# Reordering the per-batch steps of a software-pipelined cross-attention loop

### Which function is being tuned?

```python
# cross-attention, per batch b: queries layernorm(x), keys = values = ctx
qh = q.reshape(b * h, d // h, m)            # the 128 rows of a batch are the heads' channels, 16 per head
kh = k.reshape(b * h, d // h, -1)
vh = v.reshape(b * h, c // h, -1)
qk = jnp.einsum('bdm,bdn->bmn', qh, kh) * scale
ret = jnp.einsum('bmn,bcn->bcm', softmax(qk), vh)
x = x + ret.reshape(b, c, m)

# experts, over all tokens, on layernorm(x)
probs = jax.nn.softmax(x @ gate_w)                      # 64 experts
topk_w, topk_idx = lax.top_k(probs, 8)
topk_w = topk_w / jnp.sum(topk_w, axis=-1, keepdims=True)
# each token's 8 experts: silu(x @ gw) * (x @ uw) @ dw, weighted, summed,
# plus a shared expert behind a sigmoid gate
```

### What does the change do?

Only places in the lists move; no instruction is added or dropped and no shape changes. In the table, b is the batch whose work it is.

| work of batch b | engine | before: step, unit | after: step, unit |
|---|---|---|---|
| values product, two halves | PE | b + 1, 2 and 4 | the same |
| turn of the values | PE | b + 2, 1 | b + 1, 7 |
| division | DVE | b + 2, 4 | b + 2, 1 |
| turn back | PE | b + 2, 6, behind the turn of the context | b + 2, 2, ahead of the first half of the values product of batch b + 1 |
| residual, statistics | DVE | b + 2, 7 | b + 2, 3 |
| layernorm, three parts | DVE | b + 3, 0, 1, 3 | b + 2, 4, 6, 7 |
| row | ACT | b + 3, 4 | b + 3, 0 |
| turn of the row | PE | b + 3, 6 | b + 3, 1 |
| keep it | ACT | b + 3, 7 | b + 3, 2 |
| logits | PE | b + 4, 0 | b + 3, 3 |
| keep them | ACT | b + 4, 1 | b + 3, 4 |
| choice | DVE | b + 4, 2 | b + 3, 5 |
| rank | PE | b + 4, 4 | b + 3, 7 |
| slots | DVE | b + 4, 5 | b + 4, 0 |

The last batches' steps behind the loop are reduced by what the loop now takes in.

```diff
@@ -1663,32 +1663,29 @@
                         cross_shift_transposes(pe, i + 1)
                     if i + 2 < B:
                         cross_max_scores(pe, i + 2, u)
-                    if u == 0 and 0 <= i - 4 < LATE:
-                        route_logits(pe, i - 4)
-                    if u == 1 and 0 <= i - 2 < B:
-                        turn_values(i - 2)
+                    if u == 2 and 0 <= i - 2:
+                        turn_back(i - 2)
                     if u in (2, 4) and 0 <= i - 1 < B:
                         values(i - 1, u // 2 - 1)
                     if u == 6:
                         ctx_transposes(i)
-                    if u == 6 and 0 <= i - 2 < B:
-                        turn_back(i - 2)
-                    if (i, u) == (3, 1):
+                    if (i, u) == (3, 0):
                         route_counting(pe)
-                    if u == 4 and 0 <= i - 4 < LATE:
-                        route_rank(pe, i - 4)
-                    if u == 6 and 0 <= i - 3 < LATE:
+                    if u == 1 and 0 <= i - 3:
                         route_turn(pe, i - 3)
-            route_logits(pe, 12)
-            turn_values(B - 2)
+                    if u == 3 and 0 <= i - 3:
+                        route_logits(pe, i - 3)
+                    if u == 7 and 0 <= i - 1:
+                        turn_values(i - 1)
+                    if u == 7 and 0 <= i - 3:
+                        route_rank(pe, i - 3)
+            route_turn(pe, 13)
             values(B - 1, 0)
             values(B - 1, 1)
-            route_rank(pe, 12)
-            route_turn(pe, 13)
             route_logits(pe, 13)
             turn_back(B - 2)
+            route_rank(pe, 13)
             turn_values(B - 1)
-            route_rank(pe, 13)
             route_turn(pe, 14)
             turn_back(B - 1)
             route_logits(pe, 14)
@@ -1740,19 +1737,18 @@
                         query(4)
                     if u == 4 and i + 5 < B:
                         query(i + 5)
-                    if u == 7 and 0 <= i - 3 < LATE:
-                        route_keep_turned(act, i - 3)
                     if u == 7:
                         keep_values(i)
                     if u == 6 and 0 <= i - 1 < B:
                         keep_pv(i - 1)
-                    if u == 1 and 0 <= i - 4 < LATE:
-                        route_keep(act, i - 4)
-                    if u == 4 and 0 <= i - 3 < LATE:
+                    if u == 0 and 0 <= i - 3:
                         route_row(act, i - 3)
-            route_keep(act, 12)
+                    if u == 2 and 0 <= i - 3:
+                        route_keep_turned(act, i - 3)
+                    if u == 4 and 0 <= i - 3:
+                        route_keep(act, i - 3)
+            route_row(act, 13)
             keep_pv(B - 1)
-            route_row(act, 13)
             route_keep_turned(act, 13)
             route_keep(act, 13)
             route_exps(act, 0)
@@ -1803,33 +1799,30 @@
                 for u in range(XH):
                     if i + 2 < B:
                         cross_reduce_max(dve, i + 2, u)
-                    if i >= 3 and u in (0, 1, 3):
-                        ln_part(dve, i - 3, (0, 1, None, 2)[u])
-                    if u == 4 and 0 <= i - 2 < B:
+                    if i >= 2 and u in (4, 6, 7):
+                        ln_part(dve, i - 2, {4: 0, 6: 1, 7: 2}[u])
+                    if u == 1 and 0 <= i - 2:
                         normalised(i - 2)
-                    if u == 7 and 0 <= i - 2 < B:
+                    if u == 3 and 0 <= i - 2:
                         residual(i - 2)
-                    if (i, u) == (2, 3):
+                        next_stats(i - 2)
+                    if (i, u) == (2, 2):
                         count_masks(dve)
-                    if (i, u) == (3, 2):
+                    if (i, u) == (3, 0):
                         count_keep(dve)
-                    if u == 2 and 0 <= i - 4 < LATE:
-                        route_choose(dve, i - 4)
-                    if u == 5 and 0 <= i - 4 < LATE:
+                    if u == 5 and 0 <= i - 3:
+                        route_choose(dve, i - 3)
+                    if u == 0 and 0 <= i - 4:
                         route_slots(dve, i - 4)
-                    if u == 7 and 0 <= i - 2 < B:
-                        next_stats(i - 2)
-            route_choose(dve, 12)
-            ln_one(dve, B - 3)
+            route_slots(dve, 12)
             route_maxima(dve, 0)
             normalised(B - 2)
-            route_slots(dve, 12)
             residual(B - 2)
             next_stats(B - 2)
+            route_choose(dve, 13)
             ln_one(dve, B - 2)
-            route_choose(dve, 13)
+            route_slots(dve, 13)
             normalised(B - 1)
-            route_slots(dve, 13)
             residual(B - 1)
             next_stats(B - 1)
             ln_one(dve, B - 1)
```

### What does the profiler show before the change?

How to read it: one execution, slowest core, us unless ns; L and a number is a source line. 1 busy time by engine, 2 the same in 40 slices (tenths; PEclk the granted TensorE clock), 3 DMA queues, 4 the chain that set the end, 5 groups by cost and what they waited for, 6 DMA issues and landing times.

```text
span 888.9 us, 20049 instructions
## 1 busy us (share of the span) xinstructions
PE 818.3 (92%) x6317; PEld 644.1 (72%) x6317; DVE 630.6 (71%) x1858; ACT 519.6 (58%) x1101; POOL 494.4 (56%) x721
## 2 busy tenths in 40 slices
PE   4987999999999999997988888649999999999998
PEld 3766777777777777775665665427999999999665
DVE  6856687777878878778989998673382355555765
ACT  1432767676676666755766656464766665565321
POOL 3686667667566688510067777673000166666771
PEclk9995999999999999999999999856999999999899
DMA  6210111321222212136778885756788799999731
GB/s 163 70 32 4 53 54 53 89 86 55 61 85 62 87 51 62 25 89 155 208 222 265 251 251 173 249 176 213 213 239 248 223 309 308 321 316 320 236 112 52
DMA packets 126036, 138.65 MB, mean 156 GB/s; under 512 B 25318, under 2 KB 111910, under 8 KB 125934
## 3 DMA queue, kind: packets, MB, share of 16 engines
q1 hardware_dynamic: 89390, 81.79, 32.9%
q0 software_dynamic: 11520, 31.47, 11.1%
q10 hardware_dynamic: 25024, 24.12, 7.8%
HBM read 76.34 MB, written 60.83 MB: 154 GB/s over the span
## 4 chain that ended last, share of the span: by engine, by line
PE 68%; DVE 22%; issue 3%; DMA 2%; POOL 2%; ACT 1%; SPq 1%; DVEq 0%; ACTq 0%; POOLq 0%
PE bank L2397 6%; DVE xmax L1543 6%; PE bank L2422 6%; PE bank L2376 4%; PE bank L772 4%; PE bank L2218 3%; PE bank L774 3%; PE bank L2419 3%; PE bank L724 3%; PE bank L2394 3%; PE bank L801 3%; PE bank L713 2%; PE bank L805 2%; PE bank L2198 2%; PE bank L431 2%
## 5 line engine op out<-in xcount | busy, mean ns | idle before, releaser
L2587 POOL DMA_INDIRECT got_rows<-ys,slot_idx x120 | 115.5, 963 | 145.5 <-DMA ys<-xn 99.6
L962 ACT ACTIVATE probs<-bank 128x512 f32<-128x512 f32 x192 | 113.8, 604 | 85.2 <-PE bank L774 48.1
L1858 POOL DMA_INDIRECT xs<-xrow,slot_idx x120 | 115.8, 965 | 43.4 <-issue 28.9
L1710 ACT ACTIVATE probs<-bank 128x512 f32<-128x512 f32 x128 | 74.2, 596 | 44.1 <-PE bank L1610 42.8
L1543 DVE TENSOR_REDUCE xmax<-bank 128x2 f32<-128x512 f32 x128 | 85.7, 683 | 9.4 <-PE bank L1533 8.7
L772 PE MATMUL bank<-query,keys 128*128 128x256 f32 x256 | 82.5, 346 | 0.5 <-ACT probs L962 0.4
L1085 DVE TENSOR_REDUCE blockmax<-bank 128x32 f32<-128x512 f32 x96 | 63.2, 687 | 26.6 <-PE bank L724 26.6
L2672 DVE SCALAR_TENSOR_TENSOR X<-got_rows,left,X 128x256 f32<-128x256 f32 x120 | 57.9, 482 | 6.4 <-DVE X L2672 0.5
L1610 PE MATMUL bank<-query_x,keys_x 114*128 114x512 f32 x128 | 57.5, 455 | 2.8 <-DMA query_x<-xshift 2.3
L1533 PE MATMUL bank<-keys_x,query_x 112*128 112x256 f32 x256 | 56.1, 303 | 4.0 <-DVE xmax L1543 3.1
L2530 DVE TENSOR_TENSOR xrow<-owner,bank 128x256 f32<-128x256 f32 x60 | 25.3, 421 | 47.2 <-ACT owner L2477 30.0
(11 more groups left out here) (411 smaller groups left out, 2413.6 us busy)
## 6 DMA issues: line engine op xcount, KB each, us to landing
ys<-y_tile ACTq DMA_DIRECT2D x62, 256.0 KB
xs<-zero_b SPq DMA_DIRECT2D x16, 512.0 KB, 3.2
up_res<-in_w_up SPq DMA_DIRECT2D x16, 512.0 KB
ys<-xn ACTq DMA_DIRECT2D x30, 256.0 KB
keys_x<-key_rows_x SPq DMA_DIRECT2D x32, 192.0 KB
ctx_in<-in_ctx SPq DMA_DIRECT2D x32, 128.0 KB, 2.4
key_rows_x<-ctx_hi SPq DMA_DIRECT2D x256, 16.0 KB, 1.5
query_x<-xq_rows_hi SPq DMA_DIRECT2D x64, 64.0 KB
```

The source lines that it names most:

```text
L962: nc.scalar.activation(probs[:, u, :], SCORE[u % 2][:], ACT.Exp, scale=SCALE)\
L1710: nc.scalar.activation(probs4[b % 2][:, u, :], XSCORE[n % 2][:], ACT.Exp, scale=XSCALE)\
L1858: nc.gpsimd.indirect_dma_start(out=xs, out_offset=bass.IndirectOffsetOnAxis(ap=slot_idx[:, r, k:k + 1], axis=0), in_=xrow[r % XROW_RING], ...
L2587: nc.gpsimd.indirect_dma_start(out=got_rows[:, g % GOT_RING, :], out_offset=None, in_=ys[0:T * (E + 8 * r + 8), :], in_offset=bass.Indirec ...
```

### How fast was the old version?

| | |
|---|---|
| median of 3 runs | 889.09 us (887.45 to 891.78) |
| the profiled execution: its time, its span | 890.74 us, 888.9 us |
| busy share of the span, PE / DVE / ACT / POOL | 92% / 71% / 58% / 56% |
| granted TensorE clock, mean of the span | 0.954 |
| 448.6 to 534.0 us (85.4 us inside the cross loop): busy PE / DVE / ACT / POOL | 75.15 / 77.29 / 56.58 / 65.05 us |
| the same stretch: granted TensorE clock | 1.00 |
| 562 to 583 us (behind the loop): busy PE / DVE, clock | 11.70 / 13.90 of 21.00 us, 0.69 |

### What was predicted before the run?

The prediction took VectorE to set the loop's pace, busy nine tenths of a step of about 10.65 us. It summed 889.1 + 10.5 (loop idle time) - 2.5 (added work and end together) = 897 us, range 889.5 to 903.

### Did it help?

The kernel now needs 3.2% more time.

The changed kernel takes 919.18 us (median of 4 runs, 917.92 to 919.46), the kernel before 890.13 us: slower by the ratio 1.0315 (95% interval 1.0281 to 1.0348). The profiled execution has a span of 917.3 us, against 888.9 us.

What follows compares the result with a forecast made beforehand.

Steps and rivals of the forecast that it cites:

- the wait for the division: TensorE's turn back in unit 2 waits for unit 1's division, with half a values product (1.00 us) behind it before the next score.
- the wait for the slots one unit earlier: At the turn of the row, now in unit 1: claimed to be followed by enough VectorE work, with no loss counted.
- the term of 0.95 us a step: Steps 3 to 13: VectorE idles about 1.4 us instead of 0.47, adding about 0.95 us in each of 11 steps, 10.5 us.
- One layernorm and one choice more: Steps 2 to 13, where VectorE is the limit: this extra work was to cost about 2.5 us.
- the end: Behind the loop, batch 12's choice and batch 13's layernorm go, 3.6 us, not saved whole; with the added work -1 to -3 us.
- the 3.6 us that the chain's rows gave: Behind the loop: the time of batch 12's choice and batch 13's layernorm, 567.49 - 563.85 us, which go.
- The earlier sends: GpSimd's sends were to begin five units (6.6 us) earlier and gain nothing, as TensorE's own work precedes the first turned tile.

### Why the change costs 29 us, and why the prediction of 8 us was too small

**The main cause**, shown by runs. Half of a values product (1.00 us at full clock) now stands in TensorE's list behind its waits for VectorE, for the slots and then for the division, and ahead of the next scores for maxima, while VectorE's list holds one reduction there; VectorE, which sets the pace of the loop, idles until the half is done. Its idle time ahead of the reductions is 34.7 us instead of 8.7, 26.0 us more, beside 28.4 us between the profiled executions. With only the two halves moved to units 4 and 5, the changed kernel took 901.03 us instead of 919.18, and that idle time was 9.6 us. And the other way round, with only one half moved behind TensorE's wait for the slots and nothing else of the change, the kernel before took 906.68 us instead of 891.83 beside it.

**Right: where most of the time goes and by which mechanism.** The prediction read it from the list: a half of the product moves behind a wait, into the unit in which VectorE has only a reduction, and the idle time becomes about 1.4 us instead of 0.47. At full clock it is 1.44 to 1.45 us, in two steps of the changed kernel and in nearly all of the run with seven matmuls put into TensorE's wait for the slots. In that run the stretch between the turns of the maxima of steps 4 and 14 takes 119.41 us at full clock, against 107.72 us before: 11.7 us for ten steps, where 10.5 us for eleven had been predicted. One part was placed wrongly. The prediction laid the loss to the wait for the division; with the half put ahead of that wait, the kernel still took 913.9 us and VectorE still idled 1.15 us at full clock. What takes TensorE's lead is the wait for the slots one unit earlier, which the prediction took to be harmless.

**Wrong, the largest: the term of 0.95 us a step, priced at full clock.** It took 1.00 us for the half, as all rows of the loop before show, where the clock is 1.00 throughout. After the change it was 0.50 in most steps while the half ran; the half took up to 1.94 us, the idle time was 2.0 to 3.0 us, and ten steps took 130.15 us. With TensorE's wait of 1.45 us filled by seven matmuls that nobody reads, the clock stayed at 1.00 and the kernel took 905.97 us: the clock's share is 919.18 - 905.97 = 13.2 us. The prediction took the clock of the kernel before for a property of the stage; it was a property of its order of work. TensorE's wait at the turn of the row was 0.85 us and had become 1.45 us, and in the 3 us ahead of that turn TensorE was busy 0.75 to 0.98 us instead of 1.95 to 2.14. That there is less to do could have been read from the list: the slots still stand one unit ahead of the turn, but units 0 and 1 give TensorE less to do than unit 6 did. By the Trainium skill, page "TensorE: Matmul & The Clock Gate", section "A second HAM failure mode: psum-queue depth-cycling", short and frequent idle times between groups of matmuls were enough in one kernel to make the clock go back and forth between its two levels; the trace agrees, with 1.00 and 0.50 in turn within a step.

**Wrong: the loop's first steps, mis-sized.** One layernorm and one choice more in steps 2 to 13 were put at about 2.5 us, by VectorE's work alone. From step 2 to step 4 the changed kernel took 25.84 us instead of 17.48; with the seven matmuls it took 24.33, and with the halves moved 23.17. These two steps were the short ones of before, 8.3 and 9.2 us, because their batches had not come so far down the chain; started up to five units earlier, the chain makes them nearly full steps. The windows of step 2, before and with the halves moved (PE, PEld, DVE, ACT, POOL busy):

```profile
423.18:431.50 8.32, 7.95 (x70) 5.59 (x68) 6.95 (x19) 6.21 (x13) 0.73 (x1) 1.00 0.69 204
```

```profile
424.22:435.59 11.37, 8.96 (x71) 6.01 (x70) 10.35 (x37) 6.94 (x15) 0.73 (x1) 0.96 0.68 182
```

VectorE has 3.4 us more to do in this step and the step is 3.05 us longer. That is the other half of the bargain: what leaves the end of a software pipeline is added to its start. Step 3 is different: with the halves moved VectorE has only 0.8 us more to do there and the step is 2.6 us longer, at a mean clock of 0.89. In the changed kernel step 3 also holds the main cause, at a mean clock of 0.81:

```profile
439.55 0.69 DVE L1543 TENSOR_REDUCE xmax<-bank 128x2 f32<-128x512 f32 x1 [2.75 <-PE bank L1533]
```

How the 8.4 us divide between work, wait and clock was not isolated by a run of its own.

**Half right: the end.** The stretch from the last exponential to the tables' first product shrank from 21.1 to 18.0 us, near the 3.6 us that the chain's rows gave. But from step 14 to the last exponential it took 3.3 us more (2.5 with the halves moved). There, without maxima, the rows show TensorE waiting for ScalarE's copies, so nothing was gained up to the tables. That the rows wait there for GpSimd's sends was a theory that fell, though the chain that ended last passes through these sends: with the halves moved and two rows in buffers of their own, the row of batch 12 still came 9.56 us behind that of batch 11. The prediction counted -2.5 us for the added work and the end together; steps 2 to 4, steps 14 and 15 and the stretch up to the tables came to +8.6 us. Behind the tables' first product the changed kernel is 2.7 us shorter; the kernel before with one half late is shorter there too, by 1.5 us (303.53 and 304.73 against 306.26). The cause of that stays open.

**The earlier sends: right that they gain nothing, wrong that they begin earlier.** They were to begin 6.6 us earlier and began 6.9 us later, at 455.5 us instead of 448.6. The slots of the first batch were ready at 448.5 us, 0.9 us later than before, as the longer steps ate up the five units. The other part is GpSimd's own list, in which the work for a query that ScalarE's copy releases stands ahead of the sends (timeline of the changed kernel):

```profile
448.33 0.17 DVE L1940 TENSOR_SCALAR slot_idx<-slot_top 128x8 uint32<-128x8 f32 x1
...
454.56 0.74 POOL L1587 TENSOR_TENSOR ctx_lo<-xn,ctx_hi 128x256 fp32r<-128x256 f32 x1 [11.19 <-ACT ctx_hi L1570]
455.47 1.23 POOL L1851 DMA_INDIRECT xs<-xrow,slot_idx  x1 [0.17 <-issue]
```

The sends ended at 634 us instead of 610. The last one still ended ahead of TensorE's first turned tile, at 644 us, as before.

The sum of the profiled executions: 0.1 to step 2, +8.4 to step 4, +22.4 to step 14, +3.3 in steps 14 and 15, -3.0 to the tables, -2.7 behind them, together 28.4 us before rounding.

### What carries over to other kernels?

When a chain is pulled tighter through a software pipeline, look at each wait that one in-order engine has for the pacing engine: what stands behind it in the list, up to the next work that the pacing engine needs, has to be covered by what the pacing engine has to do in that very stretch. Count from the first such wait, not from the last. Put long independent work (here 1 us of values product) where the pacing engine is loaded, not behind such a wait; that was worth 18 us here. And price the long piece at both clock levels when the change adds idle time to TensorE; a clock of 1.00 in the profile before says nothing about the order after. A tighter chain also fills the pipeline's first steps (8.4 us here), so compare the steps that were short with what leaves the end.

### What did the runs show of the hardware?

- The granted clock fell to 0.50 in a loop whose TensorE was busy 83% of the time (107.47 of 130.15 us), and it fell in steps in which TensorE's longest wait was 1.44 to 1.49 us. In the step shown, the wait ended at 500.49 us, the clock was 1.00 until 501.5 us and 0.50 from 502.1 to 505.1 us, so the fall struck the work behind the wait and not the wait.
- What tips it isn't settled. In the 3 us ahead of the turn that waits for the slots, TensorE was busy 1.95 to 2.14 us in the kernel before and 1.95 to 2.45 us with seven matmuls in the wait, and the clock never fell behind it. In the changed kernel it was busy 0.75 to 0.98 us, and the clock fell in eight of ten steps. In the kernel before with one half late, it was busy 1.58 to 1.69 us with a wait of 0.85 us as before, and the clock fell in four of the steps (idle time 2.8 to 3.1 us instead of 1.68); with the halves moved, the wait was 1.34 to 1.50 us, TensorE was busy 1.52 to 1.66 us in nine of ten steps, and the clock stayed behind the wait in these nine; in the tenth it was busy 0.72 us, and the clock fell before the wait had ended.
- Seven matmuls of 128 columns that nobody reads, 1.72 us at full clock, kept it at 1.00 in all ten steps and made the kernel 13.2 us faster. Ten of them took 2.40 us, ran beyond the wait and gave 6.8 us of it back (912.73 us).
